# Level products of a delta-rule attention kernel cut into pieces of 32 weight columns, with corner matmuls and work moved off VectorE

### What does this kernel compute?

```python
def _short_conv(x, w):                       # K = 4 taps
    xp = jnp.pad(x, ((0, 0), (K - 1, 0), (0, 0)))
    y = sum((xp[:, i:i + T, :] * w[:, i] for i in range(K)))
    return jax.nn.silu(y)
...
gk = -jnp.exp(A_log)[:, None] * jax.nn.softplus(g + dt_bias.reshape(H, Dk))
...
def step(S, inp):                            # per token, per head, Dk = Dv = 128
    q_t, k_t, v_t, g_t, b_t = inp
    S = S * jnp.exp(g_t)[..., None]
    err = v_t - jnp.einsum('bhk,bhkv->bhv', k_t, S)
    S = S + b_t[..., None, None] * (k_t[..., None] * err[..., None, :])
    o_t = jnp.einsum('bhk,bhkv->bhv', q_t, S)
    return (S, o_t)
```

### What does the change do?

1. The level products. In half L, levels 0 to 4, and in half F, levels 0 to 4, each of a chunk's matmuls (128 weight columns, 128 moving columns) becomes four, each with 32 weight columns and 32 moving columns, written to the 32 PSUM partitions of its own. Level 5 of F becomes two matmuls of 32 weight and 64 moving columns, level 5 of L two of 32 and 32, level 6 of L one of 64 and 64. Level 6 of F stays. The PSUM banks of the levels are filled once at the start.
2. Corner matmuls. Levels 5 and 6 of `x_`, level 5 of `t_` (and their `z_` forms) multiply only the corner that is not zero: two of 32 rows, 32 weight columns and 32 moving columns a chunk, or one of 64, 64 and 64. `tt_` at level 6 contracts over 64 rows. The copies and additions around them follow.
3. VectorE. The first three columns of a convolution in half F took three steps with one-element-per-partition weights; now GpSimd multiplies all of them in one instruction, VectorE reduces them and adds them in. Of the softplus correction's two VectorE steps one moves to ScalarE, and the other becomes a fused one. The copy of the head's weights to the high part moves from VectorE to ScalarE.
4. The order of the calls in each engine's program is changed throughout, in the loop over the heads and after it.

```diff
@@ level
-                for b in range(C):
-                    if s == L:
-                        ins = mm(quad(LV[L])[:, b], KR[:, h % 2, L, b], decayed(h, L)[:, 0, b])
-                    else:
+                if s == L and l == LEVELS - 1:
+                    for b in range(C):
+                        ins = mm(quad(LV[L])[0:HALF, b, HALF:], KR[:, h % 2, L, b, 0:HALF], decayed(h, L)[:, 0, b, HALF:])
+                elif s == L and l == LEVELS - 2:
+                    for b in range(C):
+                        for own, other in corners():
+                            ins = mm(quad(LV[L])[own, b, other], KR[:, h % 2, L, b, own], decayed(h, L)[:, 0, b, other])
+                elif s == L:
+                    for b in range(C):
+                        for j in range(4):
+                            rows = slice(32 * j, 32 * (j + 1))
+                            ins = mm(quad(LV[L])[rows, b, rows], KR[:, h % 2, L, b, rows], decayed(h, L)[:, 0, b, rows])
+                elif l < LEVELS - 1:
+                    size = max(32, 2 * n)
+                    for b in range(C):
+                        for j in range(P // size):
+                            rows = slice(size * j, size * j + 32)
+                            some = slice(size // 2 // n * j, size // 2 // n * (j + 1))
+                            to = LV[F][rows].rearrange("p (b x m n) -> p b x m n", b=C, x=2, n=n)[:, b, :, some]
+                            ins = mm(to, KR[:, h % 2, F, b, rows], right[:, :, b, some])
+                else:
+                    for b in range(C):
                         ins = mm(quad(LV[F])[:, b], KR[:, h % 2, F, b], right[:, :, b])
                 ins.then_inc(lvl_mm[s], 1)
@@ x_
                 for b in range(C):
-                    ins = mm(quad(TI[s])[:, b], NT[:, s, l - LOW, b], TM[:, s, b])
+                    if l == LOW:
+                        ins = mm(quad(TI[s])[:, b], NT[:, s, l - LOW, b], TM[:, s, b])
+                    elif l == LEVELS - 2:
+                        for own, other in corners():
+                            ins = mm(quad(TI[s])[other, b, own], NT[own, s, l - LOW, b, other], TM[own, s, b, own])
+                    else:
+                        ins = mm(quad(TI[s])[HALF:, b, 0:HALF], NT[0:HALF, s, l - LOW, b, HALF:], TM[0:HALF, s, b, 0:HALF])
                 ins.then_inc(x_mm[s], 1)
@@ t_
                     for b in range(C):
-                        ins = mm(narrow(TI[s])[:, b], TT[:, h % 2, s, b], XL[:, s, b])
+                        if l == LOW:
+                            ins = mm(narrow(TI[s])[:, b], TT[:, h % 2, s, b], XL[:, s, b])
+                        else:
+                            for j, (own, other) in enumerate(corners()):
+                                at = slice(HALF // 2 * j, HALF // 2 * (j + 1))
+                                ins = mm(narrow(TI[s])[other, b, at], TT[other, h % 2, s, b, other], XL[other, s, b, at])
@@ conv, the halo of half F
-                        if back > 1:
-                            dve.wait_ge(halo_step, HALO * (3 * n + (QF, KF, VF).index(x)) + back - 1)
-                        nc.vector.scalar_tensor_tensor(dst[:, 0:back], tail[:, at, HALO - back:], w, dst[:, 0:back],
+                    if s == F and back == 1:
+                        done = 3 * n + (QF, KF, VF).index(x)
+                        dve.wait_ge(halo_prod, done + 1)
+                        nc.vector.tensor_reduce(halo[:, at], hprod[:, at].rearrange("p i j -> p j i"), mybir.AxisListType.X, ALU.add
+                                                ).then_inc(halo_step, 1)
+                        dve.wait_ge(halo_step, 2 * done + 1)
+                        nc.vector.scalar_tensor_tensor(dst[:, 0:HALO], src[:, 0:HALO], convw[:, at, n, HALO:TAPS], halo[:, at],
                                                        ALU.mult, ALU.add).then_inc(halo_step, 1)
+                        dve.wait_ge(halo_step, 2 * done + 2)
@@ new on GpSimd, once for each convolution of half F
+                nc.gpsimd.tensor_tensor(hprod[:, at], moved, bcast(convw[:, at, n, 0:HALO].unsqueeze(2), [P, HALO, HALO]), ALU.mult
+                                        ).then_inc(halo_prod, 1)
@@ f_low
-                dve.wait_ge(f_exp, half(n, s))
-                wait(dve, d_done, half(n, s) - 1)
-                nc.vector.tensor_scalar(fsp[:, 3], fsp[:, 1], 1.0, 1.0, ALU.add, ALU.subtract).then_inc(f_w1, 1)
                 dve.wait_ge(f_w1, half(n, s))
-                nc.vector.tensor_tensor(fsp[:, 3], fsp[:, 1], fsp[:, 3], ALU.subtract).then_inc(f_sub, 1)
+                nc.vector.scalar_tensor_tensor(fsp[:, 3], fsp[:, 3], 1.0, fsp[:, 1], ALU.subtract, ALU.subtract).then_inc(f_sub, 1)
@@ new on ScalarE: f_w, and w_top (on VectorE before)
+                nc.scalar.activation(fsp[:, 3], fsp[:, 1], ACT.Identity, bias=1.0).then_inc(f_w1, 1)
...
+                nc.scalar.copy(whh[:, m % 2], wh[:]).then_inc(w_high, 1)
@@ TensorE, once at the start
+            for s in (L, F):
+                for b in range(C):
+                    mm(quad(LV[s])[:, b], ident[:], ident[:])
@@ TensorE, the loop over the heads (its first calls)
-                level(0, h, L)
                 proj_f(n, L)
                 x_(4, p, L)
+                proj(n, KL)
+                proj_qtail(n)
                 level(0, h, F)
-                t_(4, p, L)
-                proj_qtail(n)
-                x_(4, p, F)
-                proj(n, KL)
-                level(1, h, F)
-                tt_(4, p, L)
-                level(1, h, L)
+                level(0, h, L)
                 proj(n, QF)
...
```

More of the change, by code:

```diff
@@ L116, in build @@
         pre = sb("pre", [P, 2, TH])
-        tail = sb("tail", [P, 3, HALO])
+        tail = sb("tail", [P, 3, 2 * HALO])
+        hprod = sb("hprod", [P, 3, HALO, HALO])
+        halo = sb("halo", [P, 3, HALO])
         sq = sb("sq", [P, C, P])
@@ L247, in pairs, with corners @@
             return v[:, :, :, 0, :], v[:, :, :, 1, :]
+        def corners():
+            return [(slice(HALF * j, HALF * j + HALF // 2), slice(HALF * j + HALF // 2, HALF * (j + 1))) for j in range(2)]
         def blocked(ap, n):
@@ L482, in _ @@
                 send_low(h, L)
+                weights(m)
                 fetch_blocks(h)
@@ L703, in _ @@
                 m, n, o = h + 2, h + 1, h - 2
+                level(0, h, F)
+                halo_mul(n, QF)
+                pair_blocks(1, h, L)
+                pair_blocks(1, h, F)
                 level(0, h, L)
-                pair_blocks(1, h, F)
-                pair_blocks(1, h, L)
-                level(0, h, F)
+                pair_blocks(2, h, F)
                 level(1, h, F)
-                pair_blocks(2, h, F)
+                halo_mul(n, KF)
+                softplus_a(n, L)
@@ L710, in _ @@
+                softplus_b(n, L)
                 pair_blocks(2, h, L)
                 level(1, h, L)
+                pair_blocks(3, h, F)
                 level(2, h, F)
+                level(2, h, L)
+                level(3, h, F)
                 pair_blocks(3, h, L)
[L714 to L717, removed]
+                level(3, h, L)
+                softplus_a(n, F)
+                halo_mul(n, VF)
@@ L718, in _ @@
+                pair_blocks(4, h, L)
+                softplus_b(n, F)
+                pair_blocks(5, h, L)
+                q_times_k(n)
+                pair_blocks(6, h, L)
+                level(4, h, L)
+                level(4, h, F)
                 pair_blocks(4, h, F)
-                level(3, h, F)
-                level(3, h, L)
+                inv_rms(o)
+                level(5, h, F)
                 pair_blocks(5, h, F)
-                pair_blocks(4, h, L)
-                softplus_a(n, F)
@@ L724, in _ @@
-                level(4, h, F)
-                pair_blocks(6, h, F)
[L726 to L738, removed]
+                w_rest(m)
@@ L739, in _ @@
+                level(5, h, L)
+                level(6, h, F)
+                level(6, h, L)
+                init(n, L)
+                columns(n)
+                pair_blocks(6, h, F)
                 init(n, F)
+            pair_blocks(1, H - 1, F)
             level(0, H - 1, L)
             level(0, H - 1, F)
+            pair_blocks(2, H - 1, F)
             z_clear(H - 1)
+            pair_blocks(1, H - 1, L)
+            pair_blocks(3, H - 1, F)
+            pair_blocks(4, H - 1, F)
@@ L744, in _ @@
+            pair_blocks(5, H - 1, F)
             level(1, H - 1, L)
+            pair_blocks(6, H - 1, F)
             level(1, H - 1, F)
-            pair_blocks(1, H - 1, F)
-            pair_blocks(2, H - 1, F)
-            pair_blocks(1, H - 1, L)
             pair_blocks(2, H - 1, L)
+            pair_blocks(3, H - 1, L)
+            pair_blocks(4, H - 1, L)
+            pair_blocks(5, H - 1, L)
             level(2, H - 1, L)
-            pair_blocks(3, H - 1, L)
             level(2, H - 1, F)
+            level(3, H - 1, L)
@@ L796, in _, with w_top @@
```

(168 more changed lines are left out.)

369 lines of the change are left out of this document (178 added, 191 removed).

### Where does the old version spend its time?

How to read it: one execution, slowest core, us unless ns; L and a number is a source line. 1 busy time by engine, 2 the same in 40 slices (tenths; PEclk the granted TensorE clock), 3 DMA queues, 4 the chain that set the end, 5 groups by cost and what they waited for, 6 DMA issues and landing times.

```text
span 1075.7 us, 20822 instructions; the slowest of 8 cores (1053.8 to 1075.7 us)
## 1 busy us (share of the span) xinstructions
PE 960.1 (89%) x6752; PEld 856.7 (80%) x6752; DVE 804.7 (75%) x1918; ACT 593.7 (55%) x1340; POOL 737.0 (69%) x999
## 2 busy tenths in 40 slices
PE   5475797989999999999999999999999999997995
PEld 3364686979787978898989898989888989996884
DVE  5548385878778787878787878786979686444998
ACT  2846374657566666666656566666666662123330
POOL 4387576777767877787878787878787877423341
PEclk9688798999999999999999999999999999998998
DMA  3101504030312112121212121212121211031110
GB/s 115 51 17 27 60 24 64 22 70 21 41 42 54 40 24 60 36 56 35 58 34 60 32 61 35 58 32 61 30 64 29 45 26 48 2 110 58 59 30 20
DMA packets 121370, 48.75 MB, mean 45 GB/s; under 512 B 65456, under 2 KB 116656, under 8 KB 121264
## 3 DMA queue, kind: packets, MB, share of 16 engines
q1 hardware_dynamic: 121264, 47.42, 19.6%
HBM read 35.94 MB, written 11.46 MB: 44 GB/s over the span
## 4 chain that ended last, share of the span: by engine, by line
PE 58%; DVE 23%; issue 9%; DMA 5%; ACT 3%; POOL 1%; SPq 0%; DVEq 0%; POOLq 0%; ACTq 0%
PE a L1790 17%; PE ch L1790 11%; PE tiF L1790 7%; PE lvL L1790 6%; PE lvF L1790 6%; PE tiL L1790 5%; DVE pre L1169 5%; DVE pre L1167 3%; DVE NTK L1239 3%; DMA TT<-scr_TT 2%; PE a L1883 2%; DMA scr_T<-bT 1%; DVE TT L1212 1%; DVE tiF L1380 1%; DVE acc L1458 1%
## 5 line engine op out<-in xcount | busy, mean ns | idle before, releaser
L670 POOL TENSOR_TENSOR NTK<-NTK,PB 128x256 f32<-128x256 f32 x192 | 125.7, 655 | 127.3 <-issue 72.6
L1169 DVE SCALAR_TENSOR_TENSOR pre<-a,const,pre 128x511 f32<-128x511 f32 (+2 forms) x240 | 175.5, 736 | 2.1 <-ACT pre L826 1.4
L1790 PE MATMUL lvF<-FF,NTK 128*128 128x128 f32 x896 | 122.4, 280 | 6.3 <-POOL FF L673 3.5
L1790 PE MATMUL lvL<-FL,NTK 128*128 128x128 f32 x896 | 120.0, 277 | 4.4 <-POOL FL L673 2.3
L1790 PEld LDWEIGHTS lvF<-FF,NTK 128*128 128x128 f32 x896 | 114.7, 195 | 10.4 <-POOL FF L673 4.2
L1790 PEld LDWEIGHTS lvL<-FL,NTK 128*128 128x128 f32 x896 | 110.1, 194 | 5.8 <-POOL FL L673 3.0
L673 POOL TENSOR_TENSOR FF<-FF,PB 128x512 f32<-128x512 f32 x96 | 107.8, 1123 | 0.0
L1167 DVE SCALAR_TENSOR_TENSOR pre<-tail,const,pre 128x1 f32<-128x1 f32 x144 | 91.2, 633 | 14.8 <-ACT pre L826 14.0
L1790 PE MATMUL a<-xh,whh 128*128 128x512 f32 (+1 forms) x192 | 80.4, 419 | 9.7 <-DVE pre L1169 9.4
L962 ACT COPY U<-ch 128x128 f32<-128x128 f32 x120 | 31.9, 266 | 97.3 <-PE ch L1790 96.7
L1790 PE MATMUL a<-xh,whl 128*128 128x512 f32 (+1 forms) x192 | 73.7, 384 | 0.0
(11 more groups left out here) (373 smaller groups left out, 2845.9 us busy)
## 6 DMA issues: line engine op xcount, KB each, us to landing
wh<-in_heads SPq DMA_DIRECT2D x16, 512.0 KB, 7.6
scr_A<-NTK SPq DMA_DIRECT2D x30, 256.0 KB, 2.3
TM<-scr_T SPq DMA_DIRECT2D x15, 512.0 KB, 4.1
TT<-scr_TT SPq DMA_DIRECT2D x15, 512.0 KB, 5.5
fsp<-in_experts SPq DMA_DIRECT2D x6, 384.0 KB, 3.4
ow<-in_o_w SPq DMA_DIRECT2D x16, 128.0 KB, 3.8
wh<-in_experts SPq DMA_DIRECT2D x3, 384.0 KB, 3.2
R<-in_xT SPq DMA_DIRECT2D x2, 512.0 KB, 8.0
```

The lines of the kernel that those rows point to most:

```text
L670: nc.gpsimd.tensor_tensor(kl, kl, bcast(pl[:, :, 1:2], [P, C * HALF // n, n]), ALU.mult)
L1169: nc.vector.scalar_tensor_tensor(dst[:, back:], src[:, 0:TH - back], w, dst[:, back:], ALU.mult, ALU.add).then_inc(conv_done if end else c ...
L1790: return nc.tensor.matmul(o, l, r, start=start, stop=stop)
```

### What were the times without the change?

| | |
|---|---|
| time, median of 3 runs | 1086.82 us (1080.04 to 1089.67) |
| profiled execution, its own time | 1077.97 us |
| span of its slowest core (core 7) | 1075.7 us |
| spans of the 8 cores | 1053.8 to 1075.7 us |
| mean granted TensorE clock, die 0, die 1 | 0.952, 0.956 of 2.4 GHz |
| TensorE matmul busy (share of the span) | 960.1 us (89%) |
| VectorE busy | 804.7 us (75%) |
| GpSimd busy | 737.0 us (69%) |
| ScalarE busy | 593.7 us (55%) |
| chain of work that ended last | PE 58%, DVE 23%, issue 9%, DMA 5%, ACT 3%, POOL 1% |

### What was expected?

TensorE was taken as the bound, busy 51.46 of 54 us in a head; its cheaper products save 5 us a head, a little over half counted: 2.8 us over 15 heads, 42 us, hence 1045 us, range 1000 to 1190.

### Faster or slower?

Change in run time: +3.1%.

| | before | after |
|---|---|---|
| time, median | 1086.92 us (4 runs) | 1119.83 us (4 runs, 1114.07 to 1127.69) |
| ratio to before, 95% interval | | 1.031 (1.021 to 1.041) |
| span of the slowest core | 1075.7 us | 1114.1 us |
| granted clock, die 0, die 1 | 0.952, 0.956 | 0.898, 0.890 |

The account below looks back on a forecast made before the run.

Parts of the forecast that it names:

- The step that failed: Whole kernel: a little over half of TensorE's saving of 5 us a head counts, 2.8 us a head, 42 us over 15 heads.
- The price of a call of pieces: Level products on TensorE: pieces to different PSUM partitions overlap imperfectly, 0.6 us a call for 0.89, saving 3 us a head.
- 28 ns a pass: Level products on TensorE: a call of 32 passes gains only if a pass costs less than this.
- The strongest way to the other side: Level products: no overlap, floor near 76 ns a pass, 2.4 us a call, kernel about 1290 us; slower in all 0.37.
- half that effect: Level products: half the effect of the floor near 76 ns a pass, giving some 1170 us for the kernel.
- the level-5 corners: Corner products on TensorE: about 0.6 us a head saved together.
- The steps for a convolution's first three columns: Halo steps on VectorE: most of 63.6 us in 11 heads goes, part of some 5 of 44 us a head.
- The softplus pair: Softplus correction's two steps on VectorE: about 0.9 us a head saved.

### Why was the prediction wrong?

The forecast was 1045 us, faster by 4%; the kernel took 1119.83 us, slower by 3%.

- **The main cause** is the cutting of the level products into pieces of 32 columns, with the instructions that this adds. With the pieces undone alone the changed kernel took 1064.05 us; with the pieces alone added to the kernel before it took 1139.62 us for 1086.92. Within either kernel the time rose with TensorE's number of instructions, by 7 to 9 ns for each one added.
- **How they cost it, as far as is known.** TensorE stands inside groups of pieces: 26.8 us a core between 150 and 900 us of the span, against 0 before and 0.1 with the products at full width. One product stood for 2.16 us after 20 of its 32 passes; the granted clock fell to 0.63 in the stretch behind it, and the next 8 full passes took 1.8 us for 0.89. Over the chip the clock fell from 0.95 to 0.89. In a kernel of products alone, pieces of 32 stop for about 2 us after every 256 instructions, until the next block of instructions has landed, and then are no faster than full-width products (57 us for 64 calls either way). But in the whole kernel only 2.4 of the 26.8 us lie where such a block ends. In the other stops the end of a product begun before them was late too, in all 53 of over 0.8 us where it left a record; what held TensorE there stays open.
- **The step that failed** is the one that took a little over half of TensorE's saved time as saved: "2.8 us a head, 15 heads, 42 us". I priced a call by its passes in the array and put the instructions that it takes at nothing, though the change makes 16 of them into 64. TensorE's busy time did fall, by 66 us; its idle time grew by 105 (115.6 to 220.2 us on the slowest core).
- **The price of a call of pieces.** The forecast took it that pieces to different PSUM partitions overlap, and put a call at 0.6 us; in groups without a stop it took 0.46. The pieces came out under the 28 ns a pass where they begin to gain, as assumed, and the size was too careful. Whether that is overlap or a lower price of a small pass was not told apart.
- **The strongest way to the other side** was named as pieces that don't overlap and a floor near 76 ns a pass, or half that effect: 1290 or 1170 us. The direction came true and the mechanism did not: 14 ns a pass in a group, 28 over a long run with stops. The measured 1119.83 us lies inside the stated range of 1000 to 1190, but the width of that range came from this mechanism, so that it covers the time is luck.
- **Corners and VectorE.** The corners of 32 fell from 0.89 to 0.37 us (the forecast gave the level-5 corners 0.6 us a head together; two of them alone give 1.0). The steps for a convolution's first three columns fell from 63.6 to 13.1 us in 11 heads, as forecast. The softplus pair saved 0.3 us a head, not 0.9: a fused step takes 974 ns. All of it with the new order is worth 2.1%, some 23 us, when the pieces are left out.
- **Open.** What holds TensorE in nine tenths of the idle time inside groups; whether it is the number of instructions or the pieces' shape and their turns with full products that brings it on, as both changed together; and how much of the loss is the stops and how much the low clock behind them. Every time here is that of a recorded execution, and whether recording so many instructions has a part in it wasn't tested.
- **Late stores.** On four of the eight cores most of the waiting is one wait a head, of up to 9 us, before the first product of the inverse, which needs the solved blocks by way of a store to DRAM. There the fetch behind that store goes out 7 to 12 us after it in 6 to 9 of 13 heads, on the other cores mostly after 3 to 4. Late stores are also in the kernel before (medians of 4 to 5 us on three cores) and in the changed kernel with full-width products (medians of 5 to 7 us on four cores), the fastest of all, so the pieces don't alone make them; why a core has the one or the other wasn't settled.

### What carries over to other kernels?

Count the instructions of a change beside its columns: a product cut in four is four matmuls and four weight loads, on float32 twice that. By themselves, small products used 256 instructions no faster than in 3.5 to 4.0 us over a long run: pieces of 64 columns, which use them in 3.8 us, didn't stop, and pieces of 32 did. Then look for idle times inside a group that wait for nothing, and see whether each comes after another 256 instructions and ends just after a packet of instructions has landed. Here that test tells the products alone, where every stop is of this kind, from the whole kernel, where few are: a mechanism shown in a kernel of one part has still to be looked for in the trace of the whole. A middle size may keep the cheap passes (64 columns: no stop, and 30 us for 57 in a long run), but even it lost to full width in this kernel, where full width with the other parts of the change was the fastest form run.

### What did the runs show of the hardware?

- Float32 products with 32 weight and 32 moving columns that go in turn to four groups of 32 PSUM partitions run at 9 ns a pass at full clock (228 in 2.13 us), with 64 and 64 columns at 29 ns (1024 in 30.17 us), beside 111 ns for 128 columns.
- TensorE's instructions came in packets of 16 KB, one for 256 of them (92 in the changed kernel, 53 in that of the products alone). When nothing was left, TensorE stood until 1.2 to 1.6 us after the next packet had landed.
- At the granted clock of 0.50 the pieces of 32 took 15 ns a pass between stops (128 in 1.93 us), 1.6 times as long as at 1.00, whereas full passes doubled (8 in 1.8 us for 0.89).
- The Trainium skill, under "Why this matters for your kernels" of "TensorE: Matmul & The Clock Gate", advises to put each small output at its own 32 PSUM partitions, so that the products run concurrently. The traces agree where a group is short: 14 ns a pass as the kernel shows a call, less than a quarter of 111.
